# Eighteen more idle matmuls ahead of an attention layer's first real ones

**Profile.** The page is one execution under the profiler, slowest core; times in us unless marked ns, Lnnn a source line. Parts: engine busy times, 40 slices in busy tenths (PEclk is TensorE's granted clock), DMA queues, the critical chain, the costliest instruction groups (busy, mean ns, idle before and its releaser), DMA issues.

```text
span 159.5 us, 3866 instructions; the slowest of 8 cores (155.0 to 159.5 us)
## 1 busy us (share of the span) xinstructions
PE 148.6 (93%) x1470; PEld 118.5 (74%) x1470; DVE 118.1 (74%) x445; ACT 100.9 (63%) x175; POOL 81.2 (51%) x62
## 2 busy tenths in 40 slices
PE   7489969999999999999999999999999998999991
PEld 4268963677876768878777678988776887999770
DVE  0168199999888999899989894378996977316772
ACT  3023273598998693996459859977667984164630
POOL 2000204000259989899998797997879660000000
PEclk9965699999999999999999999999999999999999
DMA  4891639900009899779986996999796978000000
GB/s 66 187 283 50 176 134 161 263 30 4 0 7 192 151 193 199 109 152 164 217 170 43 247 209 101 204 173 189 162 208 128 181 151 127 4 2 0 0 21 19
DMA packets 64492, 20.23 MB, mean 127 GB/s; under 512 B 61991, under 2 KB 63064, under 8 KB 64472
## 3 DMA queue, kind: packets, MB, share of 16 engines
q1 hardware_dynamic: 64240, 19.87, 67.0%
q10 hardware_dynamic: 232, 0.10, 0.2%
HBM read 4.29 MB, written 0.14 MB: 28 GB/s over the span
## 4 chain that ended last, share of the span: by engine, by line
PE 69%; DVE 11%; DMA 8%; ACT 5%; POOL 2%; issue 2%; POOLq 1%; SPq 0%; ACTq 0%; DVEq 0%
PE unit_sums L479 15%; PE scores L322 7%; PE scores L324 7%; PE scores L323 7%; PE unit_sums L482 7%; DMA row_parts<-in_wkt 5%; DMA key_parts<-row_parts 4%; DVE probs L346 3%; PE scores L526 3%; PE feed_forward L526 3%; PE turned_rows L439 2%; POOL row_parts L405 2%; PE feed_forward L991 2%; PE turned_rows L503 2%; PE unit_sums L964 2%
## 5 line engine op out<-in xcount | busy, mean ns | idle before, releaser
L405 POOL TENSOR_TENSOR row_parts<-probs,row_parts 128x768 f16<-128x768 f32 (+1 forms) x39 | 62.4, 1620 | 24.5 <-ACT row_parts L384 23.9
L479 PE MATMUL unit_sums<-x_key_parts,key_parts 128*128 128x128 f16 x544 | 54.0, 219 | 0.7 <-DMA key_parts<-row_parts 0.7
L367 ACT ACTIVATE probs<-probs,minus_max,scales 128x1024 f32<-128x1024 f32 (+15 forms) x32 | 41.3, 1291 | 15.3 <-DVE minus_max L361 15.0
L479 PEld LDWEIGHTS unit_sums<-x_key_parts,key_parts 128*128 128x128 f16 x544 | 43.3, 98 | 6.1 <-DMA key_parts<-row_parts 0.9
L346 DVE TENSOR_SCALAR_CACHE_REDUCE probs<-scores 128x512 f32<-128x512 f32 (+6 forms) x78 | 42.4, 554 | 5.2 <-PE scores L324 4.4
L482 PE MATMUL unit_sums<-x_key_parts,key_parts 128*128 128x128 f16 x272 | 36.1, 219 | 0.0
L322 PE MATMUL scores<-x_channel_parts,g_parts 128*128 128x512 f16 (+3 forms) x80 | 27.7, 347 | 1.9 <-DVE g_parts L1091 1.4
L482 PEld LDWEIGHTS unit_sums<-x_key_parts,key_parts 128*128 128x128 f16 x272 | 26.6, 98 | 2.3 <-issue 0.2
L323 PE MATMUL scores<-x_channel_parts,g_parts 128*128 128x512 f16 (+3 forms) x80 | 27.8, 347 | 0.0
L324 PE MATMUL scores<-x_channel_parts,g_parts 128*128 128x512 f16 (+3 forms) x80 | 27.6, 347 | 0.0
L384 ACT ACTIVATE row_parts<-probs 128x1280 f16<-128x1280 f32 (+13 forms) x14 | 15.5, 1109 | 0.3
(11 more groups left out here) (185 smaller groups left out, 227.1 us busy)
## 6 DMA issues: line engine op xcount, KB each, us to landing
key_parts<-in_xt SPq DMA_DIRECT2D x4, 256.0 KB, 8.5
w_ffn<-in_wffn SPq DMA_DIRECT2D x1, 560.0 KB, 4.0
row_parts<-in_wqt SPq DMA_DIRECT2D x2, 256.0 KB, 6.7
row_parts<-in_wkt SPq DMA_DIRECT2D x2, 256.0 KB, 7.6
wv_t<-in_wvt SPq DMA_DIRECT2D x1, 512.0 KB, 5.3
wp_then_hidden<-in_wp SPq DMA_DIRECT2D x1, 512.0 KB, 6.0
key_parts<-row_parts SPq DMA_TRANSPOSE x26, 4.8
band<-bias_lines SPq DMA_DIRECT2D x2, 72.0 KB
```

The lines of the kernel that those rows point to most:

```text
L367: act.activation(p, p, ACT.Exp, bias=nbias[:, unit:unit + 1], scale=e_scale, accum_out=sums[:, unit:unit + 1]).then_inc(exp_done, 1)
L405: pool.tensor_tensor(rows16[d % RRING][:, 1, a:b], probs[q % PRING][:, a:b], rows16[d % RRING][:, 0, a:b], ALU.subtract).then_inc(lo_done, 1)
L479: last = pe.matmul(out, own, xk16[:, 0, j, :], start=part == place == j == 0, stop=part == 1 and place > 0 and j == ORDER[s])
```

**Timings so far.**

| | before |
|---|---|
| time, median of 3 runs | 160.4 us (158.69 to 160.76) |
| the profiled execution's own time | 161.27 us |
| its span, slowest core (core 3) | 159.5 us |
| spans of cores 0 to 7 | 156.5, 158.2, 156.5, 159.5, 157.0, 155.0, 157.0, 157.0 us |
| PE / DVE / ACT busy, core 3 | 93% / 74% / 63% |
| granted TensorE clock, core 3, slices 0 to 8 / 8 to 10 / 10 to 18 / 18 to 20 / 20 to 32 us | 1.00 / 0.72 / 0.50 / 0.72 / 1.00 |
| granted TensorE clock, core 5, the same stretches | 1.00 in all |
| first matmul that passes x's largest value on (L1001), core 3 / core 5 | 19.40 / 14.46 us |
| first score matmul, cores 0 / 1 / 3 / 5 | 21.16 / 22.64 / 23.90 / 19.12 us |

**Task.**

```
x:(1,2048,128)  Wq,Wk,Wv:(16,128,64)  Wp:(1024,128)  rel_table:(33,16)
q,k,v  = x @ Wq[h], x @ Wk[h], x @ Wv[h]              # 16 heads of 64
scores = q @ k.T / sqrt(64) + rel_table[clip(s - t + 16, 0, 32)]
out    = softmax(causal(scores)) @ v, heads joined, @ Wp + bp
x      = layernorm(x + out)
h      = silu(fp4(x) @ fp4(w_gate).T) * (fp4(x) @ fp4(w_up).T)
x      = layernorm(x + fp4(h) @ fp4(w_down).T)
# fp4: in blocks of 16 along the last axis, scaled by the block's largest / 6, rounded to the FP4 grid
```

**Modification.** The number of filler matmuls that TensorE runs ahead of the first joined heads goes from 22 to 40. Each is the same 128x128 by 128x256 FP16 matmul on the zeroed tile. Nothing else differs.

```diff
         WARM_AFTER = {"attend": 26, "up": 38}
-        WARM_START, WARM_BETWEEN, X_TOP_AFTER = 22, 0, 1
+        WARM_START, WARM_BETWEEN, X_TOP_AFTER = 40, 0, 1
         ONES_SET, ID_SET = 1, 3
```

**Outcome.** Change in run time: -1.0%.

Over 19 executions each, the changed kernel took 158.16 us (median; 157.51 to 160.01), the kernel before 160.08 us in the same series. The ratio is 0.990 (95% interval 0.986 to 0.993): 1% faster, by about 1.9 us at the medians.

A forecast was written before the change was run, and what follows sets the result against it. Until the first score matmul the slowest core, core 3, was taken as bound by TensorE at half clock. All cores were to end at 155 to 156 us instead of 159.5, about 3.7 us less; forecast 156.8 us, range 155.4 to 159.2.

The forecast's parts named there:

- filling the wait keeps the clock: TensorE before the scores: fillers leave 0.8 us of core 3's 2.88 us gap; if the clock holds, first score 4.2 us sooner.
- The cost of the new fillers: TensorE ahead of the joined heads: 18 new fillers at 0.11 us each, 2 us, ending near 7.9 us.
- Core 3's first score: First score matmul on core 3: near 19.7 us instead of 23.90, 4.2 us sooner, if the clock holds.
- All cores at 155 to 156 us: End of the kernel: all cores finish at 155 to 156 us where the slowest took 159.5, about 3.7 us less.
- The time of the kernel before: Starting point of the gain: the slowest core's 159.5 us, from which about 3.7 us was to go.
- The slowest of eight: Slowest core at the end: took 159.5 us, was to end with all the others at 155 to 156 us.
- the lead is kept to the end: First score to end: cores 5 and 3 take 135.9 and 135.6 us, so an earlier first score carries through.
- The other side: Before the joined heads: late weights or x, one core's clock falls, fillers run to 9.7 us: 161.4 us; no own chance given.

**Why the prediction was right in its mechanism and wrong in its size.**

**What made the kernel faster: the clock.** With 22 fillers TensorE stands still until Wk lands (2.88 us on core 3 of the trace), on seven of the eight cores its granted clock falls to 0.50 (1.2 GHz), and the small FP32 matmuls ahead of the scores take longer (the first 16 of core 3 took 2.92 us, with 40 fillers 1.71). With 40 fillers the clock reads 1.00 (2.4 GHz) there on all eight cores of the trace. The measured gain was 1.9 us (160.08 to 158.16). That it is the clock and not the later start was shown by two kernels in which TensorE waits until 7.7 us at the least: with 22 fillers ahead of the wait the kernel took 160.83 us (joined heads at 7.7 to 8.3 us, granted clock down to 0.50 on all eight cores), with 40 fillers 158.05 us (7.7 to 8.6 us, 1.00 on all). The prediction's claim that filling the wait keeps the clock was right.

The Trainium skill ("TensorE: Matmul & The Clock Gate", Part 1) says that the clock gate follows how busy TensorE has been of late, and that this observation runs freely and does not start with the kernel. The traces agree: in one execution of the kernel before, fillers sped up on core 1 in the window from 4 us (ten of them) while core 0 still passed six in that from 5 us.

**The cost of the new fillers: right.** The prediction took 0.11 us each, 2 us in all, ending near 7.9 us. They ended at 7.2 to 8.2 us, the last ones at ten to twelve in a window of a microsecond. Core 3's first score was forecast near 19.7 us and came at 18.54: Wk, which had landed near 8.7 us in the profiled execution of the kernel before, was there by 8.07 us in this one, and from the joined heads to the matmul that passes x's largest value on it took 5.97 us, not 6.5. The 0.6 us of the earlier start are luck of this execution.

**All cores at 155 to 156 us: nearly right, core by core.** They took 154.6 to 156.2 us in the trace. Over 18 executions, 144 cores, the median core took 155.4 us.

**The time of the kernel before was the term that failed first.** The prediction forecast 156.8 us, a gain of 3.6 us, and 1.9 came. It took 3.7 us, the difference between 159.5 us, the slowest core of the profiled execution, and its new level of 155.8, and subtracted it from 160.4, the median of other executions (this gives 156.7; the forecast is 0.1 more). But the profiled one was slower than usual: 161.27 us, 1.77 us above its span. In 11 other executions of a later series, whose cores are known, the slowest core's median was 158.4 us. The sum had to be 155.8 + 1.77 = 157.6 us, not 156.8: 0.8 of the miss of 1.4 us, and readable beforehand.

**The slowest of eight was the second.** The metric takes the slowest core, whose median after the change is 156.4 us, not 155.8: the other 0.6 us. The prediction gave a range for all cores, 155 to 156 us, and took its upper part for the slowest, but the slowest of eight lies above the median core (155.4) by the ordinary spread alone. The work behind the first score has grown longer as well: the step "the lead is kept to the end" was wrong. From the first score to the end the cores took 135.3 to 135.9 us before and 135.9 to 137.1 after, 0.7 us more on average. Where the scores start sooner, other waits come due: on core 0 the band of biases (TensorE waits 1.3 us there, 0.4 before), on core 4 the transposes by DMA (1.7 us in two waits, where the eight cores of before waited once, for 0.6 to 1.1 us). And on seven cores the matmul that passes x's largest value on now waits for VectorE and x, which holds the first score at 18.9 to 19.3 us. What each of these costs in time was not measured by a run of its own.

Beside that, five of the 19 executions still had one core at 157.5 to 158.2 us, and they took 159.25 to 160.01 us. In 11 executions before, 26 of 88 cores took over 157 us, in 18 after, 5 of 144. One such core in eight is enough to give back most of the gain in that execution. It explains the upper end of the times and little of the median: without these executions the median of the slowest core is 156.2 us, still 0.4 above 155.8. That these few cores lost the clock is only inferred from their mean granted clock (0.976 to 0.987); none of them has a trace.

**The other side.** The prediction priced clock loss in spite of the fillers and an ending at 9.7 us, 161.4 us. Neither came true as the usual case. Where one core came late, in the five executions above, the time was 159.25 to 160.01 us. Too many fillers do cost, but less: with 58, and joined heads at 9.0 to 10.5 us, the kernel took 159.11 us.

**What to carry to other kernels.**

Where TensorE waits for its first operands and the work behind the wait is small matmuls, fill the wait, and look at the granted clock of the ten microseconds behind it. The wait itself remained, since the operands land no sooner; what filling gave back came after it. Here filling needed no exact count (31 fillers took 157.82 us in four executions, 40 took 158.16), but past the arrival of the operands it costs time (58 took 159.11).

For a metric that takes the slowest of eight cores, forecast the new slowest core and add the profile's own overhead to it (1.77 us here). The difference from one profiled execution must not be subtracted from the median of others.

**What the runs showed of the hardware that was not expected.**

- Records can show a granted clock of 1.00 while TensorE goes at half pace: the first fillers pass at six in a window of a microsecond, later ones at ten or eleven, both at 1.00. Their mean granted clock may mislead too: in 10 executions of the kernel with 22 fillers and the idle wait, eight of the 80 cores had a mean granted clock of 0.995 to 0.997 and yet took 158.0 to 158.6 us, as long as others with 0.965 to 0.968. None of these eight has a trace, so whether the record is wrong or something else held them back is open. The Trainium skill ("TensorE: Matmul & The Clock Gate", Part 1) warns that the trace's events of the clock gate have been observed to be unreliable and are to be cross-checked; here the pace of equal matmuls was such a check.
- A gap of 1.44 us behind 31 fillers left the clock at 1.00 (core 3), where gaps of 1.07 us (core 0) and 1.20 us (core 2) behind 22 lost it. Nine more fillers ran ahead of the longer gap, and core 0 had a second gap of 0.56 us; which of these, or what else, made the difference is not settled.
- Work of VectorE put 2.1 to 3.4 us ahead did not bring forward the landing of the DMA write that hangs on it: the write took 4.5 to 5.2 us where it had taken 1.5 to 4.0, and the reads behind it were issued at 12.6 to 14.1 us, as before (12.6 to 14.4).
